# Maxima over the partitions by two small matmuls and a row maximum, in four exchanges

**Trace summary.** One profiled execution on the slowest core, in us unless ns is written; L12 is line 12 of the kernel. 1 busy time (PEld: TensorE's weight loads), 2 busy tenths in 40 slices (PEclk: granted clock), 3 DMA queues, 4 the chain that ended last, 5 costly groups with the idle time before them and its releaser, 6 DMA issues.

```text
span 423.5 us, 6084 instructions; the slowest of 8 cores (417.6 to 423.5 us)
## 1 busy us (share of the span) xinstructions
PE 352.6 (83%) x1984; PEld 182.7 (43%) x1984; DVE 313.4 (74%) x638; ACT 228.3 (54%) x407; POOL 118.3 (28%) x98
## 2 busy tenths in 40 slices
PE   1598264969719779899899994899999999999994
PEld 1364021324315344544355572444454445445483
DVE  3584899999937679989967796356675887664874
ACT  3584542445624547675874761266556455654851
POOL 0004077444334034112111153121213521211173
PEclk9799688878959689999999996999999999999999
DMA  7946997100100103120002695200102111102131
GB/s 195 306 154 154 125 302 249 61 24 32 29 25 2 43 7 99 51 74 27 26 5 68 116 118 174 76 2 26 50 25 96 30 51 31 44 2 77 27 101 50
DMA packets 19967, 33.39 MB, mean 79 GB/s; under 512 B 2720, under 2 KB 12064, under 8 KB 19040
## 3 DMA queue, kind: packets, MB, share of 16 engines
q1 hardware_dynamic: 19936, 33.01, 29.5%
HBM read 29.72 MB, written 3.28 MB: 78 GB/s over the span
## 4 chain that ended last, share of the span: by engine, by line
issue 57%; POOL 18%; DVE 9%; DMA 8%; SPq 3%; PE 3%; POOLq 1%; ACT 0%; DVEq 0%
POOL hl L1387 8%; DMA slots<-w_exp 5%; DMA kt<-qk_rows 3%; DVE ring L687 3%; POOL v_sb L1380 3%; POOL qk_st L1403 2%; SPq L413 2%; POOL sq_u L1403 1%; POOL sq_a L1403 1%; PE wk L1435 1%; POOL agg L1366 1%; DVE hf L706 1%; DVE x_sb L554 1%; DVE slots L806 1%; PE acc L1565 1%
## 5 line engine op out<-in xcount | busy, mean ns | idle before, releaser
L687 DVE TENSOR_TENSOR ring<-ring 128x512 f32<-128x512 f32 x128 | 94.7, 777 | 35.9 <-ACT ring L1193 35.6
L1387 POOL TENSOR_TENSOR hl<-hf,hh 128x512 f16<-128x512 f32 x36 | 43.4, 1206 | 207.0 <-ACT hh L1209 191.1
L1193 ACT ACTIVATE ring<-sim 128x512 f32<-128x512 f32 x128 | 70.8, 596 | 16.8 <-PE sim L1522 13.2
L1435 PE MATMUL wk<-xh,slots 128*128 128x512 f16 x260 | 71.3, 399 | 9.6 <-DVE slots L806 9.0
L1541 PE MATMUL av<-ring,v_sb 128*64 128x512 f32 x256 | 66.9, 637 | 13.5 <-DVE ring L687 13.5
L1209 ACT ACTIVATE hh<-hf 128x512 f16<-128x512 f32 x36 | 22.6, 627 | 73.6 <-DVE hf L706 73.6
L1565 PE MATMUL acc<-slots,hh 128*128 128x256 f16 x144 | 39.9, 277 | 16.6 <-POOL hl L1387 14.9
L1435 PEld LDWEIGHTS wk<-xh,slots 128*128 128x128 f16 x260 | 23.2, 101 | 45.7 <-issue 25.0
L1435 PE MATMUL wk<-xl,slots 128*128 128x512 f16 x130 | 40.4, 393 | 0.0
L1567 PE MATMUL acc<-slots,hl 128*128 128x256 f16 x144 | 40.1, 278 | 0.0
L1566 PE MATMUL acc<-slots,hh 128*128 128x256 f16 x144 | 40.0, 277 | 0.0
(11 more groups left out here) (265 smaller groups left out, 667.3 us busy)
## 6 DMA issues: line engine op xcount, KB each, us to landing
comb<-comb_rows SPq DMA_DIRECT2D x32, 256.0 KB, 3.2
slots<-w_exp SPq DMA_DIRECT2D x6, 1152.0 KB, 16.4
comb<-head_rows SPq DMA_DIRECT2D x32, 128.0 KB, 3.1
raw_wa<-wa SPq DMA_DIRECT2D x2, 1024.0 KB, 15.5
qt<-qk_rows SPq DMA_DIRECT2D x16, 128.0 KB, 4.9
kt<-qk_rows SPq DMA_DIRECT2D x16, 128.0 KB, 8.6
qk_rows<-qk_st SPq DMA_DIRECT2D x6, 256.0 KB, 3.0
x_sb<-x SPq DMA_DIRECT2D x2, 512.0 KB, 10.5
```

The costliest lines, as they stand in the source:

```text
L687: tt(tile, tile, tile, ALU.mult).then_inc(square_done, 1)
L1193: a(ring[:, n % NR_, :], sim[n % 4][:, :], ACT.Relu).then_inc(relu_done, 1)
L1387: tt(hl[:, n % 2, :], hf[:, n % 2, :], hh[:, n % 2, :], ALU.subtract).then_inc(h_lo, 1)
L1435: ins = mm(dst, w[k], xx[k], start=first and i == 0, stop=last and i == n - 1)
```

**Timings so far.**

- median of 2 runs: 423.51 us (422.84 to 424.18)
- profiled execution, its own time: 425.3 us
- its span, slowest core: 423.5 us
- spans of the 8 cores: 417.6 to 423.5 us
- busy: TensorE, VectorE, ScalarE, GpSimd: 83%, 74%, 54%, 28%
- `partition_all_reduce`: 5 of them, median 373 ns

**Task.**

```python
xn = layernorm(x)                                # x: (16, 512, 256)
# attention: 16 heads, keys of 16, values of 64
qg, kv = split_heads(xn @ Wqg), split_heads(xn @ Wkv)
queries, gates = qg[..., :16], qg[..., 16:]
keys, values = kv[..., :16], kv[..., 16:]
queries, keys, values = l2norm(queries), l2norm(keys), l2norm(values)
attn = square(relu(einsum('bhid,bhjd->bhij', queries, keys)))
aggr = einsum('bhij,bhjd->bhid', attn, values)
att = merge_heads(tanh_norm(aggr) * tanh(silu(gates))) @ Wout
# feed-forward: 16 experts of width 128 (4 per token by a grouped router), 2 shared
g, u = xn @ gate_w[e].T, xn @ up_w[e].T
routed = sum_e combine[:, e] * ((silu(g) * u) @ down_w[e].T)
shared = (silu(xn @ sh_gate.T) * (xn @ sh_up.T)) @ sh_down.T
out = x + att + routed + shared
```

**Patch.** The maxima now go through TensorE: `turn_tops` multiplies the column of partition maxima with the identity, which lays it along a row in PSUM; VectorE takes the maximum of that row (`row_maxima`); `spread_tops` multiplies it, broadcast over 128 columns, with a small identity, which puts it on every partition. `scales` reads it from PSUM. GATE moves next to GU[1] and DO[1] in `top`, so those three share one exchange, and the gates' scale comes with the late experts'. The folds of the late experts are wanted in round 4 instead of 6, three steps a round instead of two, and the maxima of the gates and of the output projection are taken one round earlier. The late exchange's two matmuls stand in rounds 5 and 6. The 16 warming transposes at the start are laid around the first exchange, 6, 4 and 6.

```diff
-LATE_AT = 6
-FOLDS_BEFORE, FOLDS_FIRST, FOLDS_EACH = 1, 4, 2
-GATE_MAX_AT, WO_MAX_AT = (2, 3), (4, 5)
+LATE_AT = 4
+TURN_AT, SPREAD_AT = LATE_AT + 1, LATE_AT + 2
+FOLDS_BEFORE, FOLDS_FIRST, FOLDS_EACH = 1, 4, 3
+GATE_MAX_AT, WO_MAX_AT = (1, 2), (3, 4)
...
-WARM_TURNS = 16
+WARM_TURNS = 6, 4, 6
...
-        QK, VAL, GATE = range(3)
-        GU, DO = (3, 5), (4, 6)
+        QK, VAL, GATE = 0, 1, 4
+        GU, DO = (2, 5), (3, 6)
...
+            def row_maxima(n, turn, bank):
+
+                dve.wait_ge(top_turned, turn)
+                v.tensor_reduce(row_top[0:n, 0:1], bank[0:n, TOPS_AT:TOPS_AT + P], AX.X, ALU.max).then_inc(
+                    row_top_done, 1)
+
-            def scales(g, n, turn):
+            def scales(g, n, turn, bank):
...
-                    ins = v.tensor_scalar(power[:, k:k + 1], every[:, k:k + 1], floor[k], None, ALU.max)
+                    at = TOPS_AT + P + k - g
+                    ins = v.tensor_scalar(power[:, k:k + 1], bank[:, at:at + 1], floor[k], None, ALU.max)
...
+            some(norm, 2)
+            row_maxima(1, 1, acc[1])
             some(norm, 2)
             braid(scales_qk, norm)
...
+                    if b == 0 and i == TURN_AT:
+                        and_light(row_maxima(3, 4, side2))
+                    if b == 0 and i == SPREAD_AT:
+                        and_light(rest(scales(GATE, 3, 4, side)))
...
-            def largest_everywhere(g, n, turn):
-
-                pool.wait_ge(top_done, turn)
-                pool.partition_all_reduce(every[:, g:g + n], top[:, g:g + n], P,
-                                          bass.bass_isa.ReduceOp.max).then_inc(every_done, 1)
...
-                        if n == GATE_MAX_AT[-1] + 1:
-                            largest_everywhere(GATE, 1, 4)
-                        if n == LATE_AT:
-                            largest_everywhere(GU[1], 2, 5)
...
+            def turn_tops(g, n, count, bank):
+
+                pe.wait_ge(top_done, count)
+                mm(bank[0:n, TOPS_AT:TOPS_AT + P], top[:, g:g + n], id32[:, :], start=True,
+                   stop=True).then_inc(top_turned, 1)
+
+            def spread_tops(n, turn_of, bank):
+
+                at = TOPS_AT + P
+                pe.wait_ge(row_top_done, turn_of)
+                mm(bank[:, at:at + n], row_top[0:n, 0:1].to_broadcast([n, P]), id32[0:n, 0:n], start=True,
+                   stop=True).then_inc(every_done, 1)
...
+            warm_up(WARM_TURNS[0])
+            turn_tops(QK, 1, 1, acc[1])
+            warm_up(WARM_TURNS[1])
+            spread_tops(1, 1, acc[1])
+            warm_up(WARM_TURNS[2])
...
+                if n == 0:
+                    pe.wait_ge(scale_step[QK], 1)
+                    turn_tops(VAL, 1, 2, acc[1])
+                if n == 1:
+                    spread_tops(1, 2, acc[1])
...
+                if m == EARLY_TOPS_AFTER[0]:
+                    pe.wait_ge(score_done, 1)
+                    turn_tops(GU[0], 2, 3, side)
+                if m == EARLY_TOPS_AFTER[1]:
+                    spread_tops(2, 3, side)
...
+                        if b == 0 and i == TURN_AT:
+                            turn_tops(GATE, 3, 5, side2)
...
+                        if b == 0 and i == SPREAD_AT:
+                            spread_tops(3, 4, side)
```

More of the change, by code:

```diff
@@ L76 @@
 AHEAD = 2
-LATE_AT = 6
-FOLDS_BEFORE, FOLDS_FIRST, FOLDS_EACH = 1, 4, 2
-GATE_MAX_AT, WO_MAX_AT = (2, 3), (4, 5)
+LATE_AT = 4
+TURN_AT, SPREAD_AT = LATE_AT + 1, LATE_AT + 2
+FOLDS_BEFORE, FOLDS_FIRST, FOLDS_EACH = 1, 4, 3
+GATE_MAX_AT, WO_MAX_AT = (1, 2), (3, 4)
 FIRST_LOADS = 4
 CHUNKS_AFTER = 3, 6
-WARM_TURNS = 16
+WARM_TURNS = 6, 4, 6
 SCORES_AFTER = 2
+EARLY_TOPS_AFTER = 3, 4
 EXTRA_AT = (8, 10, 12, 14)
@@ L182, in build_layer @@
         up_scale, attn_scale, out_scale = sb("up_scale", [P, 2]), sb("attn_scale", [P, 2]), sb("out_scale", [P, 2])
-        sections = [slice(0, V_AT), slice(V_AT, G_AT), slice(G_AT, WA_W)]
-        QK, VAL, GATE = range(3)
-        GU, DO = (3, 5), (4, 6)
+        QK, VAL, GATE = 0, 1, 4
+        GU, DO = (2, 5), (3, 6)
+        SPLIT_BEFORE = 2
+        sections = {QK: slice(0, V_AT), VAL: slice(V_AT, G_AT), GATE: slice(G_AT, WA_W)}
+        SCALED_WITH = (GU[0], GATE)
         GU_W = 2 * KD * P
-        floor = [2.0 ** -40, 2.0 ** -40, 2.0 ** -40, 2.0 ** -6, 2.0 ** -20, 2.0 ** -6, 2.0 ** -20]
+        floor = [2.0 ** -40, 2.0 ** -40, 2.0 ** -6, 2.0 ** -20, 2.0 ** -40, 2.0 ** -6, 2.0 ** -20]
         wa_squares = [sb(f"wa_squares{g}", [P, KD]) for g in range(2)]
@@ L193, in build_layer @@
         gate_top, wo_top, warm = sb("gate_top", [P, KD]), sb("wo_top", [P, 2]), sb("warm", [P, 1])
-        top, every = sb("top", [P, 7]), sb("every", [P, 7])
+        top, row_top = sb("top", [P, 7]), sb("row_top", [4, 1])
         power, scale = sb("power", [P, 7]), sb("scale", [P, 7])
@@ L253, in build_layer @@
         side, side2, unit_bank = sim[3], sim[2], sim[0]
+        TOPS_AT = 2 * P
         first_banks = [wk, sim[0], sim[1], av, acc[0], acc[1]]
-        wa_loaded = [sem(f"wa_loaded{n}") for n in range(3)]
+        wa_loaded = {g: sem(f"wa_loaded{g}") for g in (QK, VAL, GATE)}
         exp_loaded = [sem(f"exp_loaded{n}") for n in range(EA // LOAD)]
@@ L261, in build_layer @@
         big_done, gate_max_done, wo_max_done = sem("big_done"), sem("gate_max_done"), sem("wo_max_done")
-        top_done, every_done = sem("top_done"), sem("every_done")
+        top_done, top_turned = sem("top_done"), sem("top_turned")
+        row_top_done, every_done = sem("row_top_done"), sem("every_done")
         eps_step = sem("eps_step")
-        scale_step = {g: sem(f"scale_step{g}") for g in (QK, VAL, GATE) + GU}
+        scale_step = {g: sem(f"scale_step{g}") for g in (QK, VAL, GATE, GU[0])}
         const_step, inv_a_done = [sem(f"const_step{k}") for k in range(2)], sem("inv_a_done")
@@ L425, in _ @@
             load_x(0)
-            load_wa(0)
+            load_wa(QK)
             sp.dma_start(id32[:, :], ident).then_inc(id_loaded, 16)
-            load_wa(1)
+            load_wa(VAL)
             sp.dma_start(wr[:, :, :], w_router.rearrange("(m p) e -> p m e", p=P)).then_inc(small_loaded, 16)
@@ L444, in _ @@
                 load_experts(n)
-            load_wa(2)
+            load_wa(GATE)
             sp.dma_start(raw_wo, w_out).then_inc(wo_loaded, 16)
@@ L463, in body @@
                     if i == RES_AT:
-                        sp.wait_ge(wa_lo, GATE + KD)
+                        sp.wait_ge(wa_lo, SPLIT_BEFORE + KD)
                         sp.wait_ge(stored, upto(b, 16, 0))
@@ L904, in low_gates @@
             def low_gates(m):
-                dve.wait_ge(wa_hi, GATE + m + 1)
+                dve.wait_ge(wa_hi, SPLIT_BEFORE + m + 1)
                 sec = sections[GATE]
@@ L911, in light_work @@
             def light_work(b, i, last, next_norm, next_route, values_1, values_0, heads_0):
-                if b == 0 and i == LATE_AT + 1:
-                    yield scales(GU[1], 2, 5)
+                if b == 0 and i == SPREAD_AT + 1:
                     yield constants(1)
-                if b == 0 and i == GATE_AT[0] - 1:
-                    yield scales(GATE, 1, 4)
                 if i in VN1_AT:
@@ L931, in light_work @@
                     yield some_of(values_0, 7)
-            norm, scales_qk, maxima, routing = layernorm(0), scales(QK, 1, 1), largest_early(), route(0)
+            norm, scales_qk, maxima, routing = layernorm(0), scales(QK, 1, 1, acc[1]), largest_early(), route(0)
             some(norm, NB + 5)
             braid(largest_wa(QK, 1), some_of(norm, 3))
+            some(norm, 2)
+            row_maxima(1, 1, acc[1])
             some(norm, 2)
@@ L941, in _ @@
             first_tokens_lo()
+            rest(largest_wa(VAL, KD))
+            row_maxima(1, 2, acc[1])
             some(maxima, 1)
-            rest(largest_wa(VAL, KD))
-            rest(scales(VAL, 1, 2))
+            rest(scales(VAL, 1, 2, acc[1]))
             some(maxima, 1)
@@ L951, in _ @@
             dve.wait_ge(small_loaded, SMALL)
-            some(routing, 5)
-            braid(scales(GU[0], 2, 3), some_of(routing, 4))
+            some(routing, 2)
+            row_maxima(2, 3, side)
+            some(routing, 3)
+            braid(scales(GU[0], 2, 3, side), some_of(routing, 4))
             qk_lengths(0, 0, NQ)
@@ L1171, in high_chunk @@
             def high_chunk(c):
-                act.wait_ge(scale_step[GU[part_of(c)]], SCALE_STEPS)
+                act.wait_ge(scale_step[SCALED_WITH[part_of(c)]], SCALE_STEPS)
                 act.wait_ge(lo_done, c)
@@ L1279, in whole @@
                     if b == 0 and i == GATE_AT[-1] + 1:
-                        act.wait_ge(wa_lo, GATE + KD)
+                        act.wait_ge(wa_lo, SPLIT_BEFORE + KD)
                     if i == WTA_AT:
@@ L1409, in _ @@
             pool.wait_ge(set_done, 4)
-            largest_everywhere(QK, 1, 1)
             folding = fold_late()
-            largest_everywhere(VAL, 1, 2)
```

(27 more changed lines are left out.)

**Estimate beforehand.** The prediction took GpSimd to hold up the first 150 us, late into reductions and the plain operations behind them; 423.5 - 9 - 12 = 402.5 us, with 1.5 us allowed for new waits, gave 404 us, 8 in 10 between 397 and 411.

**Outcome.** Change in run time: -4.2%.

The changed kernel takes 405.73 us, median of 12 runs, against 423.93 us for the kernel before on the same chip (10 runs): a ratio of 0.958, 95% interval 0.9555 to 0.9602, or 18.2 us less. Two of the twelve runs fell into a slower state of the chip (420.85 and 432.85 us); the ratio leaves such runs out. The profiled execution spans 405.3 us on its slowest core, 400.3 us on its fastest.

A forecast was written before the change was run, and what follows sets the result against it.

The forecast's parts named there:

- the start would give about 9 us: Start of the kernel: moving its exchanges off GpSimd saves about 9 us in all, the first exchange included.
- 2.5 us for the first exchange: Start: VectorE, held from 9.83 to 14.04 us around the first maximum, goes on some 2.5 us earlier.
- two chains of about 7 us: Start: low halves and scores' loads 7 us earlier; VectorE's 6.61 us wait under 1 us; meeting at scores, counted once.
- an exchange by two matmuls takes about 1.2 us: First exchange: two small matmuls, a maximum of a row and their hand-overs take about 1.2 us.
- the late exchanges would give 12 us of the 14.2 us: Rounds, fourth and fifth exchange: merged and off GpSimd, they win 12 of VectorE's 14.2 us idle.
- VectorE would wait about 2 us for the folds: Rounds: the remaining 2 us go to waiting for folds, wanted two rounds earlier at three steps a round.
- 1.5 for the new waits: TensorE's order: 1.5 us allowed as added cost for small matmuls and semaphore waits.
- the second batch entry is untouched: Second batch entry: the change does not affect it.
- The way to the other side: Round 4 and scores: folds and loads keep VectorE waiting, scores no earlier; 417 to 424 us; within 2% 0.05, slower 0.02.

**Why the time was what it was: right in the sum, not in all its terms.**

**Main cause.** A reduction over partitions on GpSimd costs 0.37 us by its record, but GpSimd stands still for 5.5 to 8.4 us ahead of it when it comes from plain operations, and for 6.6 to 12.6 us behind it before the next plain one. With two such reductions in the rounds of the first batch entry the stretch from the second to the tenth expert took 93.9 us; with none, 85.5 us (from GpSimd's low half of the one to that of the other, by the medians of the eight cores). Adding one reduction back to the changed kernel, of a constant that nobody reads, made that stretch 94.9 us and the whole 415.09 us instead of 405.73 (8 us more when each is set against its own runs of the kernel before); adding two in a row made it 94.7 and 414.65. So in the rounds the change wins chiefly because GpSimd no longer goes to and fro, whoever reads the result. That VectorE also waited for a number, 2.2 to 3.1 us at the last exchange, is a smaller part. For the start the same cause is argued from the traces and from two runs that each bring back a part of the delay; no run there separates it wholly from the faster exchange.

**That the start would give about 9 us: right as a total, by luck in its parts.** With the first three exchanges alone moved to TensorE the kernel took 414.04 us, a ratio of 0.975 to the kernel before, and it was 9.5 us ahead at the second expert; the changed kernel was 8.3 us ahead there. The prediction made this of 2.5 us for the first exchange, and of two chains of about 7 us that meet where the scores begin and count once: the low halves of queries and keys with the loads behind them, and VectorE's wait for the early experts' scale. The first exchange gave 0.5 us by the medians of the eight cores. The last low half of queries and keys was done 4.1 us earlier and the first scores began 4.8 us earlier, not 7. VectorE's wait did go, but the scale came only 4.3 us earlier (42.7 to 38.4). And the chains do not meet at the scores. With the early experts' exchange put back on GpSimd the scores and the scale were not late, and the second expert still came 4.2 us later, and what the traces leave as the reason is that GpSimd was late for the first expert's low half (54.3 instead of 50.5, medians); with an idle reduction that only held back the queries' and keys' low halves it came 3.5 us later. These two and the 0.5 us make 8.2, so they come nearer to adding up than to counting once. The term that the prediction left out for the start is GpSimd's way back from the third reduction, 8.3 to 9.4 us on the eight cores of the kernel before.

**That an exchange by two matmuls takes about 1.2 us: wrong for each of them.** The 1.2 us were worked out from no row, and 4.21 less 1.2 would have been 3.0 us and not the 2.5 that were taken. The first took 2.6 us on the median core (2.33 to 3.31). The 4.21 us for GpSimd were read from the core on which it took longest; the median was 3.2. The second, from the last maximum to VectorE's first step, took 2.3 to 4.5 us, where the reduction on GpSimd had taken 0.49 us, since GpSimd was already set for reductions and had nothing else to do, while the matmuls stand behind other work in TensorE's order. The third took 5.7 us, the late one 10.5 us. The step that failed was to price the exchange by its instructions and not by its place in the queue. At the third and the late exchange this did no harm that the trace shows, since VectorE had other work meanwhile.

**That the late exchanges would give 12 us of the 14.2 us in which VectorE was idle: right in kind, too large.** They gave 8.4 us, or 9.4 by the median of the eight cores' own stretches (95.0 to 85.5). The 14.2 us were read from the slowest core, whose stretch was 97.0 us. The larger part of the miss is what moving the work forward costs. From the fifth to the tenth expert the kernel gained 13.1 us (62.6 to 49.5, medians), more than the 12; but with the maxima of gates and output projection a round earlier and three folds a round (GpSimd's steps of summing the squares of the late experts' weights), it lost 4.6 us between the second and the fifth (31.4 to 36.0). A part of that work would else have stood in the later rounds, so the two figures are not independent, and no run here keeps the old schedule with the late exchanges on TensorE. On core 0, 1.2 us of the 4.6 are a maximum of the output projection, and 3.4 us are VectorE's own instructions made longer: four of layernorm together took 5.5 us instead of 3.8, three of the low weight halves 3.8 instead of 2.2.

**That VectorE would wait about 2 us for the folds: wrong.** It waited for none, neither in the changed kernel nor with the late exchange alone moved. The earlier schedule cost VectorE time through the longer instructions and the earlier maximum instead.

**The sum.** 9 + 12 less 1.5 for the new waits gave 404 us; measured were 8.3 us at the start and 8.4 us late, and 405.73 us in all, 18.2 us less than before. Of the 1.5 us that these two don't cover, about 1 us is that the time goes by the slowest core, and this core gained more than the median one: in the profiled executions the slowest span fell by 18.2 us (423.5 to 405.3), the median one by 17.1 (419.4 to 402.3). The 1.5 us that the prediction took off for new waits were not traced to a place; the first small matmul of the late exchange waited 2.42 us on core 2 and 1.0 us on core 0. That the second batch entry is untouched was right: from the tenth expert to the end the medians are 253.1 and 252.7 us. The way to the other side, folds and loads coming late and eating the gain, did not happen: the first scores, which wait for their loads, began 4.8 us earlier (55.7 to 50.9, medians).

**What to carry to other kernels.**

If GpSimd does plain operations and also reductions over partitions, price each change from one kind to the other by the idle time around it in the timeline, not by the 0.37 us of the instruction, and look at who waits for GpSimd's next plain result. Either keep the reductions next to each other or take them off the engine altogether; two small matmuls and a row maximum did it in 2.3 to 3.3 us when TensorE had little else to do, and in up to 10.5 us when they stood behind other work. To see what a wait is worth, look at it on all cores: between the second and the tenth expert the slowest core of the kernel before took 2 us more than the median one, and its first exchange took 1 us more. And work that is moved forward to make room has a price of its own, here 4.6 us of 13.1.

**What the runs showed of the hardware.**

GpSimd was idle longer on the way back from a reduction than on the way in: behind the idle reduction in round 4 it was 7.1 to 10.3 us over the eight cores, ahead of it 5.6 to 5.9 us, and at the start, while the weights are being loaded, up to 12.6 us behind one. Part of the time behind a reduction can be a wait for the next input; on core 0 with the idle reduction in round 4 the input of the next low half was there at 111.34, 7.5 us before GpSimd took it up.

TensorE's clock fell while it stood still for GpSimd, and this added to the price. On core 0, first with the idle reduction, behind TensorE's wait of 7.26 us, then in the changed kernel at the same place in the work (busy us by engine, granted clock, DMA):

```profile
120.00:124.40 4.40, 4.28 (x20) 2.58 (x20) 0.00 (x0) 0.00 (x0) 0.00 (x0) 0.67 0.09 15
```

```profile
114.00:118.00 4.00, 4.00 (x26) 2.48 (x25) 3.84 (x12) 3.37 (x6) 0.00 (x0) 1.00 0.07 24
```

The twelve matmuls of the down product took 2.51 us from the first to the start of the next product (120.12 to 122.63), against 1.31 us in the changed kernel (113.13 to 114.44), and with the idle reduction VectorE did nothing meanwhile. One followed the other every 0.21 us instead of 0.11, at the lower of the clock's two levels, 1.2 instead of 2.4 GHz. So 1.2 us of the price on this core are the clock's.

A VectorE instruction with two inputs in SBUF stood still while GpSimd worked. Core 0 of after, timeline:

```profile
68.84 1.81 POOL L1379 TENSOR_TENSOR agg<-agg 128x768 f32<-128x768 f32 x1
68.84 2.35 DVE L816 SCALAR_TENSOR_TENSOR slots<-slots,scale 128x512 f16<-128x512 f32 x1
```

and the same instruction in the next round, with no fold running:

```profile
76.77 0.74 DVE L816 SCALAR_TENSOR_TENSOR slots<-slots,scale 128x512 f16<-128x512 f32 x1
```

It took 2.35 us instead of 0.74, when a fold of 1.81 us began at the same moment; the 1.61 us more are close to the fold's length. This agrees with the Trainium skill, SBUF — State Buffer, section Who interferes with whom: a VectorE instruction with two inputs in SBUF contends with a GpSimd instruction that reads SBUF, and the port pair that the two engines share is an exclusive lock.
